# Queries regrouped through DRAM, both pairs' scores at the start of a step, and the projection behind the first values, in a fused conditioning, attention and expert kernel

**Profile.** How to read it: one execution, slowest core, us unless ns; L and a number is a source line. 1 busy time by engine, 2 the same in 40 slices (tenths; PEclk the granted TensorE clock), 3 DMA queues, 4 the chain that set the end, 5 groups by cost and what they waited for, 6 DMA issues and landing times.

```text
span 591.2 us, 10729 instructions
## 1 busy us (share of the span) xinstructions
PE 493.2 (83%) x3236; PEld 353.2 (60%) x3237; DVE 286.3 (48%) x773; ACT 267.3 (45%) x886; POOL 340.0 (58%) x379
## 2 busy tenths in 40 slices
PE   0799277899799797979799988895998999999970
PEld 0688156677577575757577766673554666565540
DVE  6484236545355353545455575675462333333321
ACT  6442345546456454646456655553452333333310
POOL 3943355557546474756564533443357878888771
PEclk9999789989999798989999997996898999999995
DMA  8924532235253433521222264420325554555558
GB/s 243 196 75 113 153 108 54 76 103 157 85 157 108 132 107 88 151 85 50 85 53 54 51 176 124 124 63 19 85 38 85 91 81 83 88 81 88 84 63 231
DMA packets 54195, 60.43 MB, mean 102 GB/s; under 512 B 18194, under 2 KB 48532, under 8 KB 54132
## 3 DMA queue, kind: packets, MB, share of 16 engines
q1 hardware_dynamic: 44036, 46.08, 27.6%
q0 software_dynamic: 9024, 12.71, 13.6%
q10 hardware_dynamic: 1088, 1.05, 0.5%
HBM read 36.62 MB, written 15.85 MB: 89 GB/s over the span
## 4 chain that ended last, share of the span: by engine, by line
PE 52%; POOL 11%; issue 11%; DVE 8%; SPq 7%; DMA 7%; ACT 4%; POOLq 0%; ACTq 0%; DVEq 0%
PE psum L916 13%; PE psum L938 6%; PE psum L702 5%; PE psum L595 5%; POOL prob L1724 5%; PE psum L714 5%; SPq L499 4%; PE psum L596 4%; PE psum L597 4%; PE psum L729 4%; DMA qT<-rot 2%; POOL rot L1708 2%; POOL rot L1709 2%; ACT prob L1048 2%; PE psum L901 2%
## 5 line engine op out<-in xcount | busy, mean ns | idle before, releaser
L1048 ACT ACTIVATE prob<-psum,nmax 128x128 f32<-128x128 f32 (+1 forms) x256 | 104.1, 419 | 109.1 <-DVE nmax L1287 105.2
L1724 POOL TENSOR_TENSOR prob<-prob,rinv 128x256 f32<-128x256 f32 (+1 forms) x128 | 103.0, 828 | 46.2 <-DVE rinv L1294 46.2
L1287 DVE TENSOR_REDUCE nmax<-psum 128x2 f32<-128x256 f32 (+1 forms) x128 | 65.3, 552 | 61.5 <-PE psum L702 60.4
L916 PE MATMUL psum<-exp_w,xtT 128*128 x188 | 93.1, 619 | 1.8 <-ACT xtT L1145 1.2
L714 PE MATMUL psum<-sm,prob 128*128 128x128 f32 x384 | 57.9, 289 | 38.6 <-POOL prob L1724 38.5
L1790 POOL DMA_INDIRECT acc<-o_sb,token x47 | 73.9, 1572 | 18.1 <-DVE o_sb L1578 8.9
L1056 ACT ACTIVATE pT<-psum 128x768 f32<-128x768 f32 x64 | 52.2, 815 | 44.9 <-PE psum L714 44.9
L714 PEld LDWEIGHTS psum<-sm,prob 128*128 128x128 f32 x384 | 44.6, 146 | 45.6 <-POOL prob L1724 42.0
L702 PE MATMUL psum<-kT,qT 64*128 64x128 f32 (+1 forms) x512 | 65.0, 376 | 0.0
L1708 POOL TENSOR_TENSOR rot<-rc,rs_ 128x256 f32<-128x256 f32 x32 | 23.3, 727 | 71.3 <-DVE rs_ L1262 51.7
L729 PE MATMUL psum<-pT,v_sb 128*64 128x256 f32 (+1 forms) x512 | 56.4, 342 | 2.9 <-DVE oT_lo L1298 2.8
(11 more groups left out here) (209 smaller groups left out, 1022.4 us busy)
## 6 DMA issues: line engine op xcount, KB each, us to landing
exp_w<-in_expw SPq DMA_DIRECT2D x16, 768.0 KB, 5.0
qT<-rot SPq DMA_DIRECT2D x256, 32.0 KB, 1.8
att_raw<-in_attw SPq DMA_DIRECT2D x8, 640.0 KB, 4.8
kT<-k_all SPq DMA_DIRECT2D x64, 64.0 KB, 3.8
k_all<-xTs SPq DMA_DIRECT2D x16, 128.0 KB
v_all<-kv_raw SPq DMA_DIRECT2D x4, 512.0 KB, 6.7
v_sb<-v_all SPq DMA_DIRECT2D x32, 64.0 KB, 3.2
total<-acc SPq DMA_DIRECT2D x8, 256.0 KB, 4.8
```

The costliest lines, as they stand in the source:

```text
L916: mm = pe.matmul(psum[:, UP_BANK + par, :], xtT[:, par, k, :], exp_w[:, bass.ds(e, 1), 0:2, k, :], start=k == 0, stop=k == KD - 1)
L1048: ins = act.activation(prob[:, p, h, keys], psum[:, score_bank(i, p, h), keys], ACT.Exp, bias=nmax[:, p, t, h:h + 1], accum_out=rsum[:, p, ...
L1287: ins = dve.tensor_reduce(nmax[:, p, t, :], psum[:, score_banks(i, p), t * P:t * P + (t + 1) * P], X, ALU.max, negate=True)
L1724: ins = pool.tensor_tensor(pr, pr, rinv[:, p, t, :, None].to_broadcast([P, 2, w]), ALU.mult)
```

**Old kernel.**

| what | value |
|---|---|
| median of 3 runs | 597.04 us (596.38 to 598.07) |
| the profiled execution, its own time | 593.13 us |
| its span in the profile | 591.2 us |
| mean granted TensorE clock | 0.936 of full |
| PE busy | 493.2 us (83%) |
| POOL busy | 340.0 us (58%) |
| DVE busy, ACT busy | 286.3 us (48%), 267.3 us (45%) |
| DMA moved | 60.43 MB, mean 102 GB/s |

**Reference program.**

```python
def _L0_cond_ref(v, q, W3, b3, W2, b2):
    q_emb = relu(q @ W3 + b3)
    x = (n * v + v.sum(axis=1, keepdims=True)) * q_emb[:, None, :]     # n = 256 tokens
    return relu(x @ W2 + b2)

def _L0_ffn_ref(x, ln_w, ff_ln_w, wq, wk, wv, wo, wg, w1, w3, w2):
    B, S, D = x.shape                                  # 4, 256, 256
    h = _rms(x, ln_w)
    q = (h @ wq).reshape(B, S, 32, 64)
    k = (h @ wk).reshape(B, S, 8, 64)
    v = (h @ wv).reshape(B, S, 8, 64)
    q, k = _rope(q, k)
    k = jnp.repeat(k, 4, axis=2); v = jnp.repeat(v, 4, axis=2)
    scores = jnp.einsum('bqhd,bkhd->bhqk', q, k) / sqrt(64)
    scores = jnp.where(causal[None, None], scores, -1e+30)
    attn = jax.nn.softmax(scores, -1)
    o = jnp.einsum('bhqk,bkhd->bqhd', attn, v).reshape(B, S, 2048)
    x = x + o @ wo
    h = _rms(x, ff_ln_w)
    topv, topi = jax.lax.top_k(h @ wg, 4)              # 16 experts
    weights = scatter of softmax(topv) at topi
    a = silu(h @ w1[e]) * (h @ w3[e]); y = a @ w2[e]   # for each expert e
    return x + sum over e of y * weights
    
result = x + _L0_ffn_ref(_L0_cond_ref(x, cond, W3, b3, W2, b2), ...)
```

**Modification.** Three things change in the steps. The rotated queries no longer go from SBUF to SBUF in eight transfers: two transfers put them into a DRAM buffer `q_part`, a third, which waits for these two, gets them in the layout of the scores; the keys are fetched by one transfer that reads them twice instead of by two. In steps before 28 TensorE makes the scores of both pairs first, then the last transposes and first values of the step before, and then the projection, with the output right behind it; VectorE's order and GpSimd's order follow. At the start of the kernel the table transpose stands behind two products, ScalarE instead of GpSimd makes the upper part of the key weights, the value weights are split behind the first normalisation, and group 0's output weights are split later.

```diff
@@ -215,6 +215,7 @@
             total = etmp("total", [P, 2, NT, D])
 
         k_all = nc.dram_tensor("k_all", (B, KV, 2, HALF, S), F32).ap()
+        q_part = nc.dram_tensor("q_part", (2, GH, 2, HALF, S), F32).ap()
         v_all = nc.dram_tensor("v_all", (B, 2, P, KV * HD), F32).ap()
         ff_line = nc.dram_tensor("ff_line", (1, D), F32).ap()
         rows_early = nc.dram_tensor("rows_early", ((B - 1) * S, ROW), F32).ap()
@@ -271,6 +272,7 @@
         val_out = [sem(f"val_out{b}") for b in range(B)]
         kT_in = [sem(f"kT_in{c}") for c in range(B)]
         v_in = [sem(f"v_in{c}") for c in range(B)]
+        q_out = [sem(f"q_out{n}") for n in range(2)]
         qT_in = [sem(f"qT_in{n}") for n in range(2)]
 
         attw_split = sem("attw_split")
@@ -482,22 +484,23 @@
                     sp.wait_ge(val_out[b], 16)
                 else:
                     sp.wait_ge(pv_ps, 2 * (n - B) + 2)
-                for h in range(2):
-                    sp.dma_start(kT[h * HD:(h + 1) * HD, c, :], k_all[b, g].rearrange("a e s -> (a e) s"))\
-                      .then_inc(kT_in[c], 16)
+                keys = k_all[b, g].rearrange("a e s -> (a e) s")
+                sp.dma_start(kT[:, c, :], keys[None, :, :].to_broadcast([2, HD, S])).then_inc(kT_in[c], 16)
                 sp.dma_start(v_sb[:, c, :, :], v_all[b, :, :, g * HD:(g + 1) * HD].rearrange("t p n -> p t n"))\
                   .then_inc(v_in[c], 16)
 
-            def queries(n, g, b, c):
-
+
+            def put_queries(n, g, b, c):
                 sp.wait_ge(rope_add, n + 1)
+                for a in range(2):
+                    sp.dma_start(q_part[n % 2, :, a, :, :], rot[:, a, :]).then_inc(q_out[n % 2], 16)
+
+            def get_queries(n, g, b, c):
+                sp.wait_ge(q_out[n % 2], 32 * (n // 2 + 1))
                 if n >= 2:
                     sp.wait_ge(score_ps, 2 * (n - 2) + 2)
-                for h in range(GH):
-                    for a in range(2):
-                        r = (h % 2) * HD + a * HALF
-                        sp.dma_start(qT[r:r + HALF, n % 2, h // 2, :], rot[h * HALF:(h + 1) * HALF, a, :])\
-                          .then_inc(qT_in[n % 2], 16)
+                sp.dma_start(qT[:, n % 2, :, :], q_part[n % 2].rearrange("(p h) a e s -> (h a e) p s", h=2))\
+                  .then_inc(qT_in[n % 2], 16)
 
             def load_raw(g):
                 sp.wait_ge(attwo_split, g)
@@ -505,13 +508,15 @@
 
             keys_out(0)
             values_out(0)
-            queries(*at(0))
+            put_queries(*at(0))
             load_keys(*at(0))
+            get_queries(*at(0))
             keys_out(1)
             values_out(1)
-            queries(*at(1))
+            put_queries(*at(1))
+            load_keys(*at(1))
+            get_queries(*at(1))
             load_raw(1)
-            load_keys(*at(1))
             keys_out(2)
             values_out(2)
             keys_out(3)
@@ -550,8 +555,9 @@
                     sp.wait_ge(acc_in, 48)
                     sp.wait_ge(rows_in, 16)
                 if n + 2 < STEPS:
+                    put_queries(*at(n + 2))
                     load_keys(*at(n + 2))
-                    queries(*at(n + 2))
+                    get_queries(*at(n + 2))
                 if n in RAW_STEPS:
                     load_raw(RAW_STEPS[n])
                 if n in SLOT_STEPS:
@@ -679,8 +685,8 @@
             def scores(i, g, b, c, p):
                 m = 2 * i + p
                 if p == 0:
-                    pe.wait_ge(qT_in[i % 2], 16 * 2 * GH * (i // 2 + 1))
-                    pe.wait_ge(kT_in[c], 32 * (i // B + 1))
+                    pe.wait_ge(qT_in[i % 2], 16 * (i // 2 + 1))
+                    pe.wait_ge(kT_in[c], 16 * (i // B + 1))
                 wait(pe, exp_set, m if routed(i) else m - 1)
                 if is_step(i, 0) and p == 0:
                     pe.wait_ge(mask_in, 16)
@@ -743,9 +749,9 @@
                                    *out_weights(g, p), p == 0, p == 1)
                 mm.then_inc(wo_ps, 1)
 
-            rope_table()
             cond_product(0)
             cond_product(1)
+            rope_table()
             cond_product(2)
             norm_T(0)
             cond_product(3)
@@ -849,18 +855,22 @@
                 prv = None if is_step(n, 0) else before(*now)
                 prv2 = None if prv is None or is_step(n, 1) else before(*prv)
                 scores(*now, 0)
+                if not routed(n):
+                    scores(*now, 1)
+                    if prv:
+                        probT(*prv, 1)
+                        value(*prv, 0)
                 if not is_step(n, STEPS - 2) and not is_step(n, STEPS - 1):
                     proj(*after(*after(*now)))
                 if is_step(n, LAST[2] + 2):
                     rows_T(0)
                 if is_step(n, STEPS - 2):
                     rows_T(2)
-                if prv:
+                if routed(n):
                     probT(*prv, 1)
                     value(*prv, 0)
-                if routed(n):
                     output(*prv2)
-                scores(*now, 1)
+                    scores(*now, 1)
                 if is_step(n, STEPS - 1):
                     ranks(0)
                     ranks(1)
@@ -999,6 +1009,13 @@
                                ACT.Relu).then_inc(y_set, 1)
                 act.wait_ge(y_set, b + 1)
 
+            def keys_hi():
+
+                act.wait_ge(kvw_in, 16 * KD)
+                for a in range(2):
+                    act.activation(k_hi[:, :, a, :].rearrange("p k (g e) -> p k g e", g=KV),
+                                   kv_raw[:, :, :, a * HALF:(a + 1) * HALF], ACT.Copy).then_inc(kvh_set, 1)
+
             def rope_spread():
 
                 act.wait_ge(rope_in, 16)
@@ -1017,6 +1034,7 @@
             colsum(3)
             cond_hi(2)
             cond_hi(3)
+            keys_hi()
             rope_spread()
             cond_out(0)
             squares(0)
@@ -1482,6 +1500,11 @@
                 first, both = slice(0, 2), slice(2, NT - 2)
                 at_first, at_both, then = (is_step(n, k) for k in (LAST[0] + 3, LAST[2] + 2, LAST[2] + 3))
                 maxima(*now, 0)
+                if not routed(n):
+                    maxima(*now, 1)
+                    inverse(*now, 0)
+                    if prv:
+                        value_lo(*prv, 0)
                 if then:
                     choose(0)
                 if not is_step(n, STEPS - 2) and not is_step(n, STEPS - 1):
@@ -1492,12 +1515,13 @@
                     residual(*prv2)
                 if at_first:
                     root_seed(first, 1)
-                inverse(*now, 0)
+                if routed(n):
+                    inverse(*now, 0)
                 if at_first:
                     root_step(first)
                 if then:
                     root_step(both)
-                if prv:
+                if routed(n):
                     value_lo(*prv, 0)
                 if not more:
                     residual(*prv2)
@@ -1505,7 +1529,8 @@
                     rows(1)
                 if at_both:
                     root_seed(both, 3)
-                maxima(*now, 1)
+                if routed(n):
+                    maxima(*now, 1)
                 if then:
                     rows(2)
                 if not more:
@@ -1683,14 +1708,12 @@
 
 
             pool.wait_ge(xql_set, B)
-            pool.wait_ge(kvw_in, 16 * KD)
             for a in range(2):
-                raw = kv_raw[:, :, :, a * HALF:(a + 1) * HALF]
+                pool.wait_ge(kvh_set, a + 1)
                 hi, lo = (w[:, :, a, :].rearrange("p k (g e) -> p k g e", g=KV) for w in (k_hi, k_lo))
-                times_one(hi, raw, [P, KD, KV, HALF]).then_inc(kvh_set, 1)
-                pool.wait_ge(kvh_set, a + 1)
-                ins = pool.tensor_tensor(lo, raw, hi.bitcast(F32), ALU.subtract)
+                ins = pool.tensor_tensor(lo, kv_raw[:, :, :, a * HALF:(a + 1) * HALF], hi.bitcast(F32), ALU.subtract)
             ins.then_inc(kv_split, 1)
+            pool.wait_ge(hn_set, 1)
             raw = kv_raw[:, :, :, HD:2 * HD]
             hi, lo = (w[:, :, :].rearrange("p k (g e) -> p k g e", g=KV) for w in (v_hi, v_lo))
             times_one(hi, raw, [P, KD, KV, HD]).then_inc(kvh_set, 1)
@@ -1698,13 +1721,11 @@
             pool.tensor_tensor(lo, raw, hi.bitcast(F32), ALU.subtract).then_inc(kv_split, 1)
             split_proj_hi(0)
             split_proj_lo(0)
-            split_out_hi(0)
-            split_out_lo(0)
 
             def rope(i, g, b, c):
                 pool.wait_ge(rope_mul, i + 1)
                 if i:
-                    pool.wait_ge(qT_in[(i - 1) % 2], 16 * 2 * GH * ((i - 1) // 2 + 1))
+                    pool.wait_ge(q_out[(i - 1) % 2], 32 * ((i - 1) // 2 + 1))
                 pool.tensor_tensor(rot[:, 0, :], rc[:, 0, :], rs_[:, 1, :], ALU.subtract)
```

(4 more changed lines are left out.)

**Outcome.** The edit cost 5.1% of the run time.

The changed kernel takes 626.81 us (median of 4, 624.68 to 631.69) against 596.71 us before (596.13 to 598.07): ratio 1.051, 95% interval 1.044 to 1.059. It is slower by 5%. The profiled executions have spans of 622.8 and 591.2 us, a difference of 31.6 us.

A forecast was written before the change was run, and what follows sets the result against it. The prediction took TensorE as the limit in undisturbed steps. It added 55 us for the output's wait, subtracted 38 for recovered idle time and clock and 8 for the start: +9, shaded to +7, 604 us, range 589 to 618.

The forecast's parts named there:

- the output's wait: In the steps, TensorE idles until VectorE has read the projection's bank: estimated 2.1 us a step, 55 us over 26 steps.
- most of the idle time and of its slow clock disappears: In the 26 steps, the slower step lets GpSimd absorb its weight-load waits, winning back about 38 of 41 us.
- the round trip: In the steps, the queries' way through DRAM has more than a step to land and should stay hidden.
- The start: Before the first step, dropping the query transfers' 7.52 us issue time, with earlier normalisation, was credited with 8 us.
- rival of 585 us: Faster, chance 0.25: the read costs only 1.4 us a step (36 us), while 38 and 10 us come back in full.

**Why the prediction was wrong: the output's wait was right, far too much was won back.**

The prediction was 604 us with a range of 589 to 618; the kernel takes 626.8 us. Slower was forecast, the size was not.

**The main cause** of the loss is that the output projection now follows the query projection in the same PSUM bank with nothing between them, so TensorE waits in every step until VectorE has read the projection. A step that nothing else disturbs grows from 8.56 to 10.22 us, 43.1 us in the 26 steps from step 2 to step 28. With the new order alone in the kernel before, the step is 10.22 us too; with the value products of the previous step's second pair put between the two projections, it is 9.27 us. But the new order alone makes the kernel only 1% slower, because 31.0 us of other losses disappear with it. The 5% needs the second half: with the new transfers as well, only 11.1 us disappear.

**The output's wait was named rightly and sized too high.** The prediction took 2.1 us a step, 55 us, because it feared that the lower half of the values, now ahead in VectorE's order, would delay the read. That work ended at 344.53, only 0.14 us after the last projection matmul had started, and the read began at 344.71 as early as it could. The cost is 1.66 us, 43 us. This error makes the forecast too slow by 12 us.

**The step that failed** is "most of the idle time and of its slow clock disappears: about 38 of 41 us". Only 11.1 us came back (39.3 to 28.2 us beyond undisturbed steps). The argument was that a slower step gives GpSimd time to absorb its waits for the raw weights, the unsplit weights that the same DMA queue fetches in six of the 26 steps. With the new order and the old transfers most of it came true: 31.0 us came back, and the kernel took 602.8 us. GpSimd then waited 48.7 us for the six loads (35.6 us in the kernel before), and TensorE hardly felt it.

What the prediction left out is that the new transfers make these loads later. From the end of the rotation, the eight old transfers and the raw load behind them let GpSimd go on after 9.7 us on average (new order, old transfers); the two puts, the wait until they have landed, the get and the raw load take 11.7 us (the changed kernel). Of the 2.0 us, 1.2 are a later issue of the load and 0.8 a longer time from its issue to GpSimd's start. The wait for the puts is long in itself, 5.1 us after the second was issued (198.03 to 203.12), but it replaces 5.8 us in which the queue issued eight transfers (189.92 to 195.69). The 2 us then grow on their way to TensorE. GpSimd's six waits come to 60.6 us, 11.9 more; TensorE's waits for probabilities between steps 2 and 28 rise from 7.7 to 18.9 us, and its busy time from 227.6 to 235.6 us for the same work, at a granted clock of 0.97 instead of 1.00. These 11 and 8 us are the difference between the 8.3 us lost beyond undisturbed steps with the old transfers and the 28.2 us lost in the changed kernel. With the raw load alone moved ahead of everything in its step, 1.5 us are lost and the kernel takes 594.4 us, 32 us less, level with the kernel before.

The prediction did look at the round trip, but asked only whether the queries arrive in time. They do, nearly: TensorE waits 2.5 us for them right before step 2 and 1.0 us in the 26 steps. It did not ask what stands behind the wait in the queue. The Trainium skill, page "DMA: Bandwidth & Descriptors", section "Latency and other measured facts", says that a transfer's fixed cost of about 2 us is mostly the receipt from the target memory, and that HBM, the chip's DRAM, is the slowest target. The 5.1 us measured here is longer than that figure, and no run here divides it into receipt and transfer.

**The start** was credited with 8 us and gave 1.3, which is within the scatter between executions (two traces of kernels that are the same up to step 2 have it start at 87.4 and 89.3 us). The nearly eight microseconds saved in the queue were spent waiting: the next keys' load went at 56.82 us, after the values and the keys had been stored, and the store that GpSimd needs was issued at 60.52 us with the raw weights ahead of it. It landed at 67.58 us, against 67.70 us before. The prediction had named this wait and then credited the sum in full.

**The sum** with measured terms: 43.1 - 11.1 - 1.3 + 0.8 for the routing and expert part = 31.5 us, the 31.6 us between the two spans. The forecast's own terms gave +9, shaded to +7 without a reason; its rival of 585 us took 10 us for the start where the sum took 8. The 55 us taken too high hid 12 us of the other errors, which is luck.

**Where two losses hide each other.** The parts do not add: the order alone costs 5 us, the transfers alone 9 us, the whole change 30 us. Under the new order TensorE bears waits of GpSimd up to some length at little cost, and the transfers push them beyond it. The reverse shows as well: halving the output's wait in the changed kernel gave 11.0 us (8.7 us between the traces) where 24.6 us were removed, since 18.0 us came back as longer waits and a lower clock behind the raw load; with the raw load first the same move gave 15.1 us (18.4 us between the traces).

**What stays open.** Why the puts take so long to land was not tried. During the 5.1 us the DMA engines were busy 27% of the time and moved 71 GB/s, so they were not full (190 GB/s in the 5.3 us of the raw load after it). The key fetch changed along with the queries, from two transfers into one that reads the keys twice, and the small value load behind it landed 7.6 us after its issue instead of 3.2 us. No run has the new key fetch without the new query transfers, so the later raw load may be due to either. Nor was it tested whether it is the longer step or GpSimd's own new order (normalise before rotate) that keeps its waits from TensorE.

The other changes at the start were not run by themselves; the traces show 1.3 us, no more than scatter, for them and the transfers together up to step 2. In the kernel before, moving the raw load ahead took away 20.6 of the 39.3 us beyond undisturbed steps, not the 33 that had been expected; GpSimd then waited 30.0 us (16.6 us before the move) for the eight query transfers before it could reuse their source. Whether these waits alone make up the remaining 18.7 us was not tried.

**What to carry to other kernels.**

Before two products that share a bank are moved next to each other, count what stands between them: the reader's time becomes idle time of TensorE in every step, 1.66 us here. When a wait is put into a queue that issues its transfers in order, look at what is issued behind it: the transfer that waits may be in time and the one behind it late, here by 2 us each time, for 20 us in all. And do not credit slack with absorbing a wait until the wait's own length after the change is known.

**What the runs showed of the hardware.**

- Two puts of 128 KB each into DRAM were known to have landed only 5.1 us after the second was issued, while keys and values were being fetched and the DMA engines were busy only 27% of the time; the page before shows 1.8 us for a 32 KB transfer from SBUF to SBUF. Sizes and shapes differ, so the two do not compare DRAM with SBUF alone.
- After TensorE stood still for 1.70 us it went on at full clock (six transposes in 0.87 us, granted clock 1.00 over 204 to 207 us, 2.4 GHz); after 3.35 us the same six took 1.54 us (granted clock 0.51 from 211.5 to 215.0 us, which is 1.2 GHz, and 1.00 from 215 to 216 us; together 0.68 over 213 to 216 us). A wait of 1.47 us in every step left the clock at 1.00 or 0.99 in the kernels where little else waited:

```profile
204.00:207.00 3.00, 3.00 (x27) 1.94 (x28) 1.93 (x4) 1.67 (x6) 3.00 (x5) 1.00 0.13 33
```

```profile
213.00:216.00 3.00, 3.00 (x21) 1.64 (x19) 0.85 (x2) 0.81 (x1) 2.81 (x4) 0.68 0.19 42
```

The first line is the kernel with the new order alone, the second the changed kernel (busy time by engine, then granted clock, DMA share and GB/s). So in this place a wait that grew by 1.65 us cost about 3 us: the two steps around it took 25.43 us instead of 22.20 us. The Trainium skill, page "TensorE: Matmul & The Clock Gate", Part 1, says that the clock is halved after idling and restored by activity. The two lines agree: the half clock follows the longer wait, and full clock is back after steady work.
